# Edge sorting in a graph network kernel: the two node ids of an edge carried as one bf16 number and taken apart by GpSimd

## The edit

The ids s and d of an edge (0 to 127 each) become one number with the bits 8192 + 128 s + d in its upper half, which is a bf16 with exponent field 64 + s and mantissa d. One table of ids is turned and copied out in place of two, `values` multiplies once, `fill` writes 49 columns in place of 98, and ScalarE copies them to `pair2`. GpSimd takes the number apart with five small instructions in a row (read as an integer, scaled, rounded by adding and subtracting a large number, the rest scaled), and `turn` waits for the last of them. Some semaphores of the later stages are merged, since the new code needs two.

```diff
@@ first stage
-                        nc.vector.tensor_scalar(blkS[:, :, :].bitcast(f32), eS[:, :, :], 1.0, None,
-                                                ALU.add).then_inc(s_dvec, 1)
-                        nc.vector.tensor_scalar(blkD[:, :, :].bitcast(f32), eD[:, :, :], 1.0, None,
-                                                ALU.add).then_inc(s_dvec, 1)
+                        nc.vector.scalar_tensor_tensor(out=blkD[:, :, :].bitcast(f32), in0=eS[:, :, :],
+                                                       scalar=float(P), in1=eD[:, :, :], op0=ALU.mult,
+                                                       op1=ALU.add).then_inc(s_dvec, 1)
+                        dve.wait_ge(s_dvec, 9)
+                        nc.vector.tensor_scalar(blkS[:, :, :], blkD[:, :, :].bitcast(f32), float(64 * P), 65536.0,
+                                                ALU.add, ALU.mult).then_inc(s_dvec, 1)
...
-                        for t in range(5):
+                        for t in range(4):
@@ VectorE, values
-                            for v in range(2):
-                                nc.vector.tensor_tensor(
-                                    pairs(val[p][:, v], None), pairs(oh[p][:, :, :], None),
-                                    idP[:, v, ds(t0, WIN), :].unsqueeze(2).to_broadcast([P, WIN, SB // 2, 2]),
-                                    ALU.mult).then_inc(q_val, 1)
+                            nc.vector.tensor_tensor(
+                                pairs(val[p], None), pairs(oh[p][:, :, :], None),
+                                idP[:, ds(t0, WIN), :].unsqueeze(2).to_broadcast([P, WIN, SB // 2, 2]),
+                                ALU.mult).then_inc(q_val, 1)
@@ TensorE, fill
-                            wait(pe, q_tab, b - 1)
+                            wait(pe, q_pair, b - 1)
                             for j in range(WIN):
                                 last = nc.tensor.matmul(
-                                    pS[p][:, 0:2 * NB].rearrange("p (v s) -> p v s", v=2), ohr[p][:, j, :],
-                                    val[p][:, :, j, 0:NB], start=j == 0, stop=j == WIN - 1,
-                                    skip_group_check=True)
+                                    pS[p][:, 0:NB], ohr[p][:, j, :], val[p][:, j, 0:NB], start=j == 0,
+                                    stop=j == WIN - 1, skip_group_check=True)
@@ TensorE, turn
-                            pe.wait_ge(q_tab, b + 1)
+                            pe.wait_ge(q_tab, 2 * b + 2)
@@ ScalarE, leave
-                            nc.scalar.activation(tab[:, ds(b, 1)].rearrange("p o v s -> p (o v s)"),
-                                                 pS[p][:, 0:2 * NB], ACT.Copy).then_inc(q_tab, 1)
+                            wait(act, q_field, 3 * b - 3)
+                            nc.scalar.activation(pair2[p][:, :], pS[p][:, 0:NB], ACT.Copy).then_inc(q_pair, 1)
@@ GpSimd, new
+                        def ids(b, p):
+
+                            pool.wait_ge(q_pair, b + 1)
+                            wait(pool, q_tab, 2 * b - 2)
+                            near, whole = field[p][:, 0, :], field[p][:, 1, :]
+                            nc.gpsimd.tensor_scalar(near, pair2[p][:, :].bitcast(i32), 2.0 ** -23,
+                                                    1.0 / 256 - 63.5, ALU.mult, ALU.add).then_inc(q_field, 1)
+                            pool.wait_ge(q_field, 3 * b + 1)
+                            nc.gpsimd.tensor_scalar(whole, near, BIG, None, ALU.add).then_inc(q_field, 1)
+                            pool.wait_ge(q_field, 3 * b + 2)
+                            nc.gpsimd.tensor_scalar(tab[:, b, 0, :], whole, -BIG, None, ALU.add).then_inc(q_tab, 1)
+                            pool.wait_ge(q_tab, 2 * b + 1)
+                            nc.gpsimd.tensor_tensor(near, near, tab[:, b, 0, :], ALU.subtract).then_inc(q_field, 1)
+                            pool.wait_ge(q_field, 3 * b + 3)
+                            nc.gpsimd.tensor_scalar(tab[:, b, 1, :], near, float(P), P / 2 + 0.5, ALU.mult,
+                                                    ALU.add).then_inc(q_tab, 1)
```

More of the change, by code:

```diff
@@ L120, in gnn @@
             keyC = sb("keyC", [P, NT], f32, c0)
-            idP = sb("idP", [P, 2, NT, 2], bf16, c0)
+            idP = sb("idP", [P, NT, 2], bf16, c0)
             loP = sb("loP", [P, NT, 2], bf16, c0)
@@ L284, in _ @@
                                 dve.wait_ge(s_colps, n + 1)
-                                if t % 3 == 0:
-                                    nc.vector.tensor_copy((keyC, keyQ)[t // 3][:, g * P:g * P + k],
+                                if t % 2 == 0:
+                                    nc.vector.tensor_copy((keyC, keyQ)[t // 2][:, g * P:g * P + k],
                                                           pT[n % 4][:, 0:k]).then_inc(s_colout, 1)
                                 else:
-                                    pair = loP if t == 4 else idP[:, t - 1]
+                                    pair = (idP, loP)[t // 2]
                                     nc.vector.tensor_copy(
@@ L324, in _ @@
                         for t, r in enumerate((keyR[:, :, :], blkS[:, :, :].bitcast(f32),
-                                               blkD[:, :, :].bitcast(f32), hiR[:, :, :].bitcast(f32),
-                                               loR[:, :, :].bitcast(f32))):
+                                               hiR[:, :, :].bitcast(f32), loR[:, :, :].bitcast(f32))):
                             pe.wait_ge(s_dvec, 10)
-                            if t == 3:
+                            if t == 2:
                                 pe.wait_ge(s_code, 4)
@@ L346, in gnn @@
                 oh = [sb(f"oh{i}", [P, WIN, SB], bf16, c1) for i in range(2)]
-                nv, nr = 2 * WIN * SB, WIN * P
-                val = [work[:, i * nv:(i + 1) * nv].rearrange("p (v j s) -> p v j s", v=2, j=WIN)
-                       for i in range(2)]
+                nv, nr = WIN * SB, WIN * P
+                val = [work[:, i * nv:(i + 1) * nv].rearrange("p (j s) -> p j s", j=WIN) for i in range(2)]
+                pair2 = [sb(f"pair{i}", [P, NB], f32, c1) for i in range(2)]
+                field = [sb(f"field{i}", [P, 2, NB], f32, c1) for i in range(2)]
+                BIG = 1.5 * 2 ** 23
                 ohr = [work[:, 2 * nv + i * nr:2 * nv + (i + 1) * nr].rearrange("p (j r) -> p j r", r=P)
@@ L372, in gnn @@
                  q_tab, q_row, q_rowout, q_rowdma0, q_rowdma1, q_stat, q_fin, q_kq, q_code, q_deg, q_degout,
-                 q_tsum, q_lnS, q_lnM, q_lnQ, q_lnD, q_lnR, q_lnB, q_xn) = (
+                 q_pair, q_field, q_tsum, q_lnS, q_lnM, q_lnQ, q_lnD, q_lnR, q_lnB, q_xn) = (
                     sem("q_" + n) for n in
@@ L376, in gnn @@
                      "tab", "row", "rowout", "rowdma0", "rowdma1", "stat", "fin", "kq", "code", "deg", "degout",
-                     "tsum", "lnS", "lnM", "lnQ", "lnD", "lnR", "lnB", "xn"))
+                     "pair", "field", "tsum", "lnS", "lnM", "lnQ", "lnD", "lnR", "lnB", "xn"))
                 T0 = 28
@@ L524, in fill @@
                             pe.wait_ge(q_ohr, b + 1)
-                            pe.wait_ge(q_val, 2 * b + 2)
-                            wait(pe, q_tab, b - 1)
+                            pe.wait_ge(q_val, b + 1)
+                            wait(pe, q_pair, b - 1)
                             for j in range(WIN):
                                 last = nc.tensor.matmul(
-                                    pS[p][:, 0:2 * NB].rearrange("p (v s) -> p v s", v=2), ohr[p][:, j, :],
-                                    val[p][:, :, j, 0:NB], start=j == 0, stop=j == WIN - 1,
-                                    skip_group_check=True)
+                                    pS[p][:, 0:NB], ohr[p][:, j, :], val[p][:, j, 0:NB], start=j == 0,
+                                    stop=j == WIN - 1, skip_group_check=True)
                             last.then_inc(q_slot, 1)
@@ L698, in _ @@
                                              ).then_inc(v_root, 1)
+                    @block.gpsimd
+                    def _(pool):
+                        def ids(b, p):
[13 more added lines that the diff above has]
+                                                    ALU.add).then_inc(q_tab, 1)
+                        for b in range(NB):
+                            ids(b, b % 2)
+                        pool.wait_ge(q_tab, 2 * NB)
                     @block.sync
@@ L1260, in gnn @@
                 pF = [ps(f"h_pf{i}", [P, 2, 4, D], ci) for i in range(3)]
-                h_mv, h_std, h_rstd, h_nmr, h_xr, h_tr, h_xt, h_mm, h_hv, h_z, h_y0, h_y1, h_hi, h_rem, h_mid, h_lo = (
-                    sem("h_" + n) for n in ("mv", "std", "rstd", "nmr", "xr", "tr", "xt", "mm", "hv", "z", "y0", "y1",
+                h_mv, h_std, h_rstd, h_nmr, h_xr, h_tr, h_xt, h_mm, h_hv, h_y0, h_y1, h_hi, h_rem, h_mid, h_lo = (
```

(18 more changed lines are left out.)

## What the kernel has to compute

```python
h = relu(layernorm(x))
# layer 0, twice: GCN with out = D^-1/2 (A + I) D^-1/2 (h @ W) + b, relu
deg = segment_sum(ones, dst)
out = segment_sum((h @ W)[src] * (dinv[src] * dinv[dst])[:, None], dst)
x = x + relu(out + b)
# layer 1: for each edge |h[dst] - h[src]| and h[src], summed per node, divided by the node's count
x = x + layer1(relu(layernorm(x)), src, dst)
```

## The kernel as it stood

| What | Before |
|---|---|
| median of 3 runs | 2811.51 us (2809.43 to 2812.28) |
| the profiled execution, its own time | 2811.27 us |
| its span | 2809.4 us |
| its mean granted TensorE clock | 0.969 |
| busy over the span: TensorE / VectorE / ScalarE / GpSimd | 2610.0 / 2490.1 / 1678.7 / 153.5 us |
| of 200 to 300 us, busy: TensorE / VectorE / ScalarE / GpSimd | 79.67 / 94.89 / 36.34 / 0.00 us, granted clock 0.81 |
| of 300 to 400 us, busy: TensorE / VectorE / ScalarE / GpSimd | 79.93 / 98.92 / 37.14 / 0.00 us, granted clock 0.91 |

### One profiled run, no edit

The page is one execution under the profiler, slowest core; times in us unless marked ns, Lnnn a source line. Parts: engine busy times, 40 slices in busy tenths (PEclk is TensorE's granted clock), DMA queues, the critical chain, the costliest instruction groups (busy, mean ns, idle before and its releaser), DMA issues.

```text
span 2809.4 us, 79311 instructions
## 1 busy us (share of the span) xinstructions
PE 2610.0 (93%) x29886; PEld 2199.7 (78%) x29886; DVE 2490.1 (89%) x2866; ACT 1678.7 (60%) x3061; POOL 153.5 (5%) x416
## 2 busy tenths in 40 slices
PE   5778776999999989998899999999999999999998
PEld 4667665666666778886588888888888888888887
DVE  8999997999999867775799999999999999999997
ACT  1433333888888820002677777777777777777776
POOL 1000000000000000000001010010101001010101
PEclk9887998999999999999999999999999999999999
DMA  2000001333434368883244444444444444454442
GB/s 78 4 3 3 4 3 50 154 162 159 168 157 168 149 211 273 272 270 103 79 116 114 115 111 115 113 111 114 114 112 113 113 113 113 113 113 113 113 113 63
DMA packets 167918, 328.99 MB, mean 117 GB/s; under 512 B 35376, under 2 KB 133914, under 8 KB 167706
## 3 DMA queue, kind: packets, MB, share of 16 engines
q1 hardware_dynamic: 165962, 327.29, 40.1%
q10 hardware_dynamic: 1872, 0.59, 0.1%
HBM read 244.66 MB, written 83.16 MB: 117 GB/s over the span
## 4 chain that ended last, share of the span: by engine, by line
PE 50%; DVE 0%; DMA 0%; ACT 0%; POOL 0%; issue 0%; SPq 0%; POOLq 0%; DVEq 0%
PE pAg L1702 21%; PE pD L1686 14%; PE pD L1689 14%; PE pFin L1721 1%; PE pTr L1713 0%; DMA pick<-slot_rows 0%; DVE msg L1555 0%; DVE msg L1559 0%; ACT msg L1773 0%; DVE pick L1538 0%; POOLq L1460 0%; POOL e_base L1519 0%; POOL e_base L1512 0%; SPq L1463 0%; POOL e_ownp L1523 0%
## 5 line engine op out<-in xcount | busy, mean ns | idle before, releaser
L1686 PE MATMUL pD<-nega,pick 128*128 128x128 bf16 x7203 | 798.1, 220 | 8.2 <-DVE pick L1538 8.2
L1689 PE MATMUL pD<-gp,pick 128*128 128x128 bf16 x7203 | 795.6, 219 | 0.0
L1702 PE MATMUL pAg<-msg,put 128*128 128x512 f32 x2401 | 644.9, 408 | 1.4 <-DVE msg L1559 1.4
L1686 PEld LDWEIGHTS pD<-nega,pick 128*128 128x128 bf16 x7203 | 498.5, 98 | 77.7 <-issue 67.5
L1773 ACT ACTIVATE msg<-pD 128x896 fp32r<-128x896 f32 x343 | 316.1, 922 | 398.2 <-PE pD L1689 398.2
L1689 PEld LDWEIGHTS pD<-gp,pick 128*128 128x128 bf16 x7203 | 504.4, 98 | 0.0
L1702 PEld LDWEIGHTS pAg<-msg,put 128*128 128x128 f32 x2401 | 425.7, 189 | 80.4 <-issue 1.8
L1555 DVE TENSOR_TENSOR msg<-pD,msg 128x896 fp32r<-128x896 f32 x343 | 374.4, 1092 | 122.0 <-ACT msg L1773 122.0
L1546 DVE TENSOR_TENSOR put<-iotaF,slotA 128x896 fp32r<-128x896 f32 x343 | 371.2, 1082 | 0.0
L1559 DVE SCALAR_TENSOR_TENSOR msg<-pD,msg 128x896 fp32r<-128x896 f32 x343 | 370.4, 1080 | 0.0
L1208 ACT ACTIVATE b_area<-b_pA 128x1024 bf16<-128x1024 f32 (+1 forms) x364 | 310.8, 884 | 80.5 <-PE b_pA L1136 78.3
(11 more groups left out here) (212 smaller groups left out, 2462.4 us busy)
## 6 DMA issues: line engine op xcount, KB each, us to landing
pick<-slot_rows SPq DMA_DIRECT2D x686, 224.0 KB, 3.6
adj<-b_area SPq DMA_DIRECT2D x84, 896.0 KB, 3.5
g_ring<-adj SPq DMA_DIRECT2D x84, 512.0 KB, 4.4
g_ring<-adj SPq DMA_DIRECT2D x84, 384.0 KB, 4.0
dinvT<-scales SPq DMA_DIRECT2D x1, 3136.0 KB, 11.6
out<-e_res SPq DMA_DIRECT2D x48, 64.0 KB, 2.7
slot_rows<-rowS SPq DMA_DIRECT2D x98, 12.2 KB
adj<-b_area SPq DMA_DIRECT2D x7, 224.0 KB, 2.7
```

The costliest lines, as they stand in the source:

```text
L1686: nc.tensor.matmul(pD[p][:, k, :], pick[c][:, k * P:(k + 1) * P], nega[q][:, t, :], start=t == 0, stop=False)
L1689: last = nc.tensor.matmul(pD[p][:, k, :], pick[c][:, COLS + k * P:COLS + (k + 1) * P], gp[:, c * CH + k, t, :], start=False, stop=t == 2)
L1702: last = nc.tensor.matmul(pAg[q][:, :, :, :].rearrange("p t v d -> p (t v d)"), put[p][:, k, :], msg[p][:, k, :, :, :].rearrange("p t v d ...
```

## Forecast, written ahead of the run

It took TensorE's round, lengthened by waiting for GpSimd's chain, as the bound: 10.4 us, 1.9 more than now, x 49 = 93, less 3 us in the first stage, about 2900 us; range 2755 to 2955.

## On the chip

Slower: a run takes 5.7% more time than it did.

| What | Before | After |
|---|---|---|
| median | 2811.65 us (2809.43 to 2812.28) | 2970.22 us (2965.61 to 2972.00) |
| ratio, 95% interval | | 1.0568 (1.0553 to 1.0583) |
| the profiled execution, its own time | 2811.27 us | 2969.37 us |
| its span, mean granted clock | 2809.4 us, 0.969 | 2967.6 us, 0.902 |
| first `encode` starts / the reduction behind the last block starts | 43.7 / 456.0 us | 41.0 / 609.4 us |

The kernel is 158 us slower, and 153 us of that (609.4 - 456.0) are there when the sorting stage ends. The first stage gave back 2.7 us (43.7 - 41.0).

What follows compares the result with a forecast made beforehand.

Steps and rivals of the forecast that it cites:

- VectorE saves one multiplication of 1.09 us in each of 49 blocks: Sorting stage, VectorE: one values multiplication fewer per block, 49 x 1.09 = 53 us saved.
- the first stage about 3 us: First stage: the change takes away about 3 us of copies.
- the chain takes about 5 us: Sorting stage: five dependent GpSimd instructions before turn, 1.8 us undisturbed, about 5 if they get in only between VectorE's.
- the third: Third of the five GpSimd instructions: claimed to wait for slots (2.55 us), two going beside the short codes, others awaiting encode.
- Turn and count take 2.5 us: Sorting stage, TensorE: turn and count claimed to take 2.5 us of each round.
- fill and degrees 2.6: Sorting stage, TensorE: fill and degrees claimed to take 2.6 us of each round.
- the round is 10.4 us: Sorting stage: TensorE's round per block with the disturbed chain, 1.9 us more than now.
- The sum itself: TensorE's round: fill and degrees 2.6, ScalarE 0.5, GpSimd chain about 5, turn and count 2.5, given as 10.4 us.
- ScalarE's 0.5 us: Sorting stage: ScalarE's part of TensorE's round, claimed at 0.5 us.
- a start from 8.5 us a block: Sorting stage before the change: taken as about 415 us, 8.5 us for each of 49 blocks.
- The way to the other side: Sorting stage: GpSimd and VectorE don't block each other, round about 7.5 us, kernel about 2765 us; faster given 0.36.

## Afterwards

### Why the prediction had the right direction and the wrong size

The main cause of the 158 us: TensorE's order puts `turn` (it turns the id tables), which needs what GpSimd makes, ahead of `count` (the counts within buckets), which VectorE needs. GpSimd's five small instructions take 0.24 to 0.35 us each when none of VectorE's long ones with two inputs in SBUF stands beside them. They took 4.6 us in the mean, since they didn't get past those: `slots` (2.56 us, the one-hot over ranks) above all. TensorE waited 188.5 us in the stage for the last of the five. With `turn` moved one block later and everything else kept, the same changed kernel took 2757.85 us in place of 2970.22. About half of the 158 us is the clock that TensorE lost by waiting: with its wait filled by useless products the changed kernel took 2890.19 us.

Point by point:

- *VectorE saves one multiplication of 1.09 us in each of 49 blocks, about 53 us, and the first stage about 3 us.* Right. The multiplications fell from 102.6 to 53.2 us, the first stage by 2.7 us; with `turn` one block later, so that TensorE's wait was gone, the kernel was 54 us faster than before the change (2757.85 against 2812.22). The saving was there, behind a longer path.
- *Five dependent GpSimd instructions come onto TensorE's path and don't get past VectorE's instructions with two inputs in SBUF; the chain takes about 5 us.* Right in kind, and a little too long: 5.05 us in one round and 4.28 in the next, 4.6 in the mean. Which one waits was forecast wrong: three of the five mostly went through beside or before the short `codes`, and the fourth or the fifth, not the third, waited for `slots`. Keeping the 2.56 us `slots` instruction back until the chain was done, by one added wait, brought the two slowest GpSimd instructions from 1.45 and 1.49 us to 0.28 and 0.24 and the kernel to 2819.89 us. The same five on VectorE took 1.33 us, the kernel 2834.24 us.
- *Turn and count take 2.5 us, fill and degrees 2.6, so the round is 10.4 us and the time 2900 us.* Turn and count are the term that failed. The 2.5 us stand in the trace of the kernel before at a granted clock of 1.00 (2.49 us). In the changed kernel TensorE waits 3.8 us in the mean of a round (188.5 us in 49), and the clock is 0.55 in the stretch of 300 to 400 us, where it was 0.91 before, and 0.50 during turn and count: the lower of its two levels (1.2 and 2.4 GHz). Turn and count took 3.34 us there, and 4.01 in the 17 rounds that also turn `xn`, as the round of the 2.5 us did. That is about 3.6 us in the mean, 1.1 more than forecast.
- *The sum itself.* By the forecast's own terms, with ScalarE's 0.5 us and the chain's 5, it is 10.6 us and about 2911 us, not 10.4 and 2900. A block took 11.6 us: against those terms 1.1 us more for turn and count, 0.2 more for fill to the end of the copies (3.26 us against 3.1), 0.2 for the hand back, which the sum leaves out, and 0.4 less for the chain, each rounded. The 1.2 us between 10.4 and 11.6 make 59 us of the 70 missed. The rest is a start from 8.5 us a block where the stage before took 8.4 (5 us), and 5 us behind the stage. The latter is no larger than what the changed kernels differ by among each other: the part behind the stage took 2353 us in the kernel before, 2358 in the changed one, and 2351 to 2359 in its four variants.
- *What the clock alone costs.* With TensorE's wait filled by 56 products a block that nobody reads, turn and count took 1.92 us in the round read out in place of 3.34, and the kernel 2890.19 us in place of 2970.22. That this lies near the forecast 2900 us is in part luck: it had turn and count at 2.5 us in every round, where only 17 of 49 have the work that makes it 2.5 at this clock, and a sum that is 0.2 us short.
- *The way to the other side: the engines don't block each other, 7.5 us a round, 2765 us.* Not what happens: with `turn` one block later, GpSimd's instruction beside `values` took 1.17 us and the one beside `slots` 2.56. The time of 2765 us was nonetheless a fair one for a kernel in which nobody waits for the chain (2757.85 us).

The measured 2970 us lie outside a range that ended at 2955, because nothing in the sum lets the clock fall when TensorE is made to wait. What a new wait costs is its length and what it does to the clock of the work around it, where that work is on the same ring. A low clock alone doesn't make the kernel slow: with the wait added before `slots` it was 0.59 to 0.71 (100 to 400 us), and the time within 0.4% of the kernel before.

What stays open: which property of VectorE's instructions matters was not isolated. GpSimd ran in 0.24 us beside `ranks`, which reads PSUM, and not beside those with two bf16 inputs in SBUF; a kernel that changes only where an input lies wasn't tried.

### What to carry to other kernels

Before work goes to an idle engine, ask who waits for it and what runs beside it: a link of a GpSimd chain that is issued beside a long VectorE instruction with its inputs in SBUF lasts until that one ends, here 2.6 us for 0.24 to 0.28. The chain took 4.6 us in the mean, and 2.5 us in the round read out when `slots` was held back. If the results aren't needed at once, consume them a round later: that one move turned +158 us into -54 us. And a wait on TensorE's path is to be priced with the lower clock for everything on that path, here 3.34 us for 1.92.

### What the runs showed of the hardware

In the rounds read out GpSimd and VectorE took turns, one instruction each, when both had work. A GpSimd instruction issued beside a running `slots` or `values` had ended 0.1 to 0.2 us behind it (2.62 us beside 2.56, 1.17 beside 1.08), although the next VectorE instruction was already at hand. That next one waited in its turn: `encode` took 1.16 us behind such a GpSimd instruction and 1.09 otherwise. So here a dense VectorE didn't starve GpSimd, and lost little itself; in the kernel with the later `turn` it lost about 0.06 us on `encode` and 0.05 on the second of `codes` (346 ns against 299).

The Trainium skill, SBUF — State Buffer, section "Who interferes with whom", says that a VectorE instruction with two SBUF inputs and a GpSimd instruction that reads SBUF block each other, and that the second one to issue blocks until the first finishes. The traces agree, with the durations above; the reduction from PSUM left GpSimd its 0.24 us.

Waiting lowered TensorE's granted clock. With a wait of 3.8 us a round the clock was 0.55 to 0.57 from 100 to 600 us; with the same wait filled by 56 products it was 0.90 to 0.98 from 100 to 500. So the changed kernel became 80 us faster by 56 x 49 useless products, and 150 us faster by one more wait on VectorE.
